# Column sums of V on Pool, the maxima of a key tile apart, reciprocals in four pieces, and the maxima's row behind the tile's P.V and sum rounds

## What was changed

In the masked layer, Pool adds the eight tiles of V into one tile of 128 x 512 (`vsum`, in the memory of `rz`) behind the first K step, and `CS` sums that tile over its partitions, with one matmul for each head instead of eight. In both layers, where a tile carries three units of maxima, the units stand before, between and behind the score rounds and the P.V rounds: one unit, a score round, one unit, a score round, P.V and sums, one unit. The transposed row (`mneg`) moves behind the tile's P.V and sum rounds, except in pair 5. The reciprocals of the masked layer are taken in four pieces of 128 columns instead of two of 256, so `norm` has seven parts instead of five, over seven tiles instead of five.

```diff
@@ -51,7 +51,7 @@
 
     units = lambda p: [("sm", p, h, t) for h in range(2) for t in range(TT)]
     ahead = [m for p in range(1, 6) for m in units(p)] + units(7)[:7] + units(6) + units(7)[7:]
-    norm_at = {n: (n,) for n in range(5)} if masked else {4: (0,)}
+    norm_at = {n: (n,) for n in range(7)} if masked else {4: (0,)}
     steps = []
     due = []
     for p in range(PAIRS):
@@ -76,26 +76,21 @@
                         steps.append(("load", "xk", k + 2))
             steps += [("st", p, kt, 0, c) for c in range(NC_)]
             misc = due
-            due = []
             rate = MAXIMA[p][kt]
-            for n in range(rate):
-                m = ahead.pop(0)
-                if n == 2:
-                    continue
-                steps.append(m)
-                if m[2:] == (1, TT - 1):
-                    due.append(("mneg", m[1]))
-            late = [m] if rate == 3 else []
+            units_ = [ahead.pop(0) for n in range(rate)]
+            due = [("mneg", m[1]) for m in units_ if m[2:] == (1, TT - 1)]
             parts = block_parts(masked, *before) if before[0] >= 0 else ()
             if not rate:
                 steps += [("pv", *before, part) for part in parts[:1]]
                 parts = parts[1:]
-            steps += [("st", p, kt, 1, c) for c in range(NC_)]
-            steps += misc
-            for m in late:
-                steps.append(m)
-                if m[2:] == (1, TT - 1):
-                    due.append(("mneg", m[1]))
+            if rate == 3:
+                steps += [units_[0], ("st", p, kt, 1, 0), units_[1], ("st", p, kt, 1, 1)]
+            else:
+                steps += units_ + [("st", p, kt, 1, c) for c in range(NC_)]
+            if p == 5:
+                steps += misc
+                misc = []
+            late = units_[2:]
             if masked and p == 0 and kt == 6:
                 steps.append(("RZ",))
             if not masked and p > 0 and kt == 2:
@@ -104,7 +99,7 @@
                 steps.append(("EX", kt - 5))
             if masked and nxt and p == 7:
                 steps += [("mask", kt), ("mload", kt + 2)]
-            steps += [("pv", *before, part) for part in parts]
+            steps += [("pv", *before, part) for part in parts] + late + misc
             if masked and kt not in DIRECT[p]:
                 steps.append(("add", p, kt))
             if p > 0 and kt in norm_at:
@@ -142,7 +137,7 @@
             steps += [m for n in range(TT) for m in (("mask", n), ("mload", n + 2))]
         else:
             steps += [("turn_in",), ("EX", 0), ("EX", 1)]
-    parts = range(5) if masked else range(1)
+    parts = range(7) if masked else range(1)
     tail = [[] for _ in range(TT)]
     if att:
         tail[0] += [] if masked else [("sel", PAIRS - 1)]
@@ -185,6 +180,7 @@
         more = after[:1] + [("split", "wq", 0), ("split", "wq", 1)] + after[1:]
         if masked:
             ks = [[("K", g, c)] for c in range(NC_) for g in range(KT)]
+            ks[0].append(("vsum",))
             for n, step in enumerate(more):
                 ks[n].append(step)
             ks[len(more) - 1] += [("load", "xq", 0), ("load", "xq", 1), ("mxload", 0), ("mxload", 1)] + store
@@ -300,7 +296,7 @@
             self.first, self.body = len(self.at[0]), len(self.at[1])
 
     loads = Chunks(lambda s: s[1] == "load")
-    pool_splits = Chunks(lambda s: s[1] == "split" and not fast(s[0], s[2]))
+    pool_splits = Chunks(lambda s: s[1] == "vsum" or (s[1] == "split" and not fast(s[0], s[2])))
     two_engine = lambda s: (s[1] == "split" and fast(s[0], s[2])) or s[1] == "xs" or (s[1] in ("K", "Q") and s[2] == 0)
     his = Chunks(lambda s: two_engine(s) or s[1] == "ct")
     los = Chunks(two_engine)
@@ -393,6 +389,7 @@
             vmean = sb("vmean", [P, KT])
             vm = sb("vm", [P, 2, KT, P], F32R, at=place["u"])
             rz = sb("rz", [P, D])
+            vsum = sb("vsum", [P, D], at=place["rz"])
         else:
             wsm_raw = sb("wsm_raw", [P, KT, 2 * H])
             wsm = sb("wsm", [P, 2, KT, 2 * H], F32R)
@@ -774,6 +771,19 @@
                         for h in range(2):
                             op(h)
                         pool.drain().then_inc(added, 1)
+                    elif kind == "vsum":
+                        for t in (TT - 2, TT - 1):
+                            half_emptied(pool, sec, ("V", t))
+                            alone(pool)
+                        if sec.att:
+                            half_emptied(pool, sec, ("out", TT - 1))
+                            alone(pool)
+                        rows_ = lambda t: v[:, t, :, :].rearrange("p h d -> p (h d)")
+                        pool.tensor_tensor(vsum[:, :], rows_(0), rows_(1), ALU.add)
+                        for t in range(2, TT):
+                            pool.drain()
+                            pool.tensor_tensor(vsum[:, :], vsum[:, :], rows_(t), ALU.add)
+                        pool.drain().then_inc(pool_split, 1)
                     elif kind == "bo":
                         pool.wait_ge(const_in, 16 * CONSTS)
                         pool.wait_ge(res_in, residuals.upto(sec, ("res",)) * 16)
@@ -940,10 +950,11 @@
                                                 eye[0:2 * H, 0:2 * H])
                     elif kind == "CS":
                         j = step[1]
+                        pe.wait_ge(pool_split, pool_splits.upto(sec, ("vsum",)))
                         for h in range(4):
-                            for t in range(TT):
-                                last = pe.matmul(bank[DH * h:DH * (h + 1), 0:1], v[:, t, 4 * j + h, :],
-                                                 ones[:, 0:1], start=(t == 0), stop=(t == TT - 1))
+                            a = DH * (4 * j + h)
+                            last = pe.matmul(bank[DH * h:DH * (h + 1), 0:1], vsum[:, a:a + DH], ones[:, 0:1],
+                                             start=True, stop=True)
                     elif kind == "out":
                         t = step[1]
                         if t == 0:
@@ -1354,12 +1365,12 @@
                             alone(dve)
                             dve.tensor_scalar(u[:, 1, :], acc[:, 1, :], 1e-30, None, ALU.max).then_inc(sums_taken, 1)
                             dve.drain()
-                        elif part < 3:
-                            some = u[:, 1, (part - 1) * CH // 2:part * CH // 2]
+                        elif part < 5:
+                            some = u[:, 1, (part - 1) * CH // 4:part * CH // 4]
                             dve.reciprocal(some, some)
                             dve.drain()
                         else:
-                            c = part - 3
+                            c = part - 5
                             a = 2 * DH * (p % 2)
                             rows_ = slice(2 * DH * c, 2 * DH * (c + 1))
                             last = dve.tensor_tensor(q_raw[a:a + 2 * DH, p // 2, c * CH:(c + 1) * CH], u[rows_, 0, :],
```

## The program it belongs to

```python
# layer 0, per batch and head
alignment = inner @ outer.T / sqrt(dh)
attn = softmax(alignment) * aperture[:, None] * expression[None, :]
attn = attn / (attn.sum(-1) + 1e-8)
out0 = rotate(attn @ v) @ Wout

# layer 1, per batch and head
scores = where(mask == 0, -1e9, q @ k.T / sqrt(32))
out1 = concat(softmax(scores) @ v) @ Wo.T + bo
# a query whose keys are all masked gets the mean of V's rows over the 1024 keys
```

## Where the time went without the edit

| | before |
|---|---|
| time, median of 3 | 4634.78 us (4632.2 to 4635.7) |
| profiled execution, time | 4627.98 us |
| profiled execution, span | 4625.9 us |
| TensorE matmul busy | 4153.1 us (90%) |
| VectorE busy | 2547.5 us (55%) |
| Pool busy | 1743.2 us (38%) |
| ScalarE busy | 1699.0 us (37%) |
| granted TensorE clock, mean | 0.952 |

### Profiler output for the unedited kernel

One profiled execution on the slowest core, in us unless ns is written; L12 is line 12 of the kernel. 1 busy time (PEld: TensorE's weight loads), 2 busy tenths in 40 slices (PEclk: granted clock), 3 DMA queues, 4 the chain that ended last, 5 costly groups with the idle time before them and its releaser, 6 DMA issues. The chain is left out here.

```text
span 4625.9 us, 66773 instructions
## 1 busy us (share of the span) xinstructions
PE 4153.1 (90%) x21492; PEld 2421.7 (52%) x21492; DVE 2547.5 (55%) x4031; ACT 1699.0 (37%) x3116; POOL 1743.2 (38%) x1232
## 2 busy tenths in 40 slices
PE   5899899989999984899989998999999499999998
PEld 3443643454365423644554355436543377777776
DVE  2564455346545633477557655755674455555554
ACT  1354154425534540244335433442344222222222
POOL 2213222412232112276427633762473244444443
PEclk9999999989999997899999999999999699999998
DMA  2221222132223204322332143224220400000000
GB/s 86 63 63 48 79 67 64 49 92 51 51 79 79 59 24 152 77 42 56 114 101 49 49 146 83 42 61 143 67 48 9 148 22 29 33 28 29 28 28 12
DMA packets 136667, 294.91 MB, mean 64 GB/s; under 512 B 19888, under 2 KB 38192, under 8 KB 136304
## 3 DMA queue, kind: packets, MB, share of 16 engines
q1 hardware_dynamic: 125808, 273.07, 21.9%
q10 hardware_dynamic: 10496, 17.31, 1.0%
HBM read 145.87 MB, written 43.25 MB: 41 GB/s over the span
## 5 line engine op out<-in xcount | busy, mean ns | idle before, releaser
L1103 ACT ACTIVATE probs<-half 128x512 f32<-128x512 f32 x2048 | 1112.7, 595 | 1013.7 <-PE half L907 465.7
L904 PE MATMUL half<-stack 97*128 97x512 f32 x2048 | 876.5, 492 | 64.3 <-ACT probs L1103 28.7
L1334 DVE TENSOR_REDUCE mx<-wide 128x1 f32<-128x1024 f32 x512 | 601.9, 1220 | 554.2 <-PE wide L865 547.7
L1330 DVE CUSTOM_DVE_ANT_0 wide<-wide,mask_q 128x1024 f32<-128x1024 f32 x512 | 617.6, 1248 | 279.0 <-PE wide L865 261.7
L865 PE MATMUL wide<-stack 96*128 96x512 f32 x2048 | 652.8, 434 | 90.1 <-DVE mx L1330 39.4
L904 PEld LDWEIGHTS half<-stack 97*128 97x128 f32 x2048 | 374.7, 194 | 675.3 <-ACT probs L1103 318.0
L769 POOL TENSOR_TENSOR psums<-psums,probs 128x1024 f32<-128x1024 f32 x232 | 550.0, 2390 | 157.6 <-ACT probs L1103 138.3
L1720 PE MATMUL work_e<-w_in_e,x_e 128*128 128x512 f32 x2304 | 573.7, 401 | 19.1 <-DVEq L1976 11.3
L848 PE MATMUL acc<-probs,v 128*32 128x512 f32 x4096 | 552.3, 609 | 3.0 <-ACT u L1072 3.0
L865 PEld LDWEIGHTS wide<-stack 96*128 96x128 f32 x2048 | 389.2, 197 | 215.3 <-DVE mx L1330 66.6
L1720 PEld LDWEIGHTS work_e<-w_in_e,x_e 128*128 128x128 f32 x2304 | 429.8, 191 | 120.8 <-issue 20.8
(11 more groups left out here) (235 smaller groups left out, 4753.5 us busy)
## 6 DMA issues: line engine op xcount, KB each, us to landing
stack<-qk SPq DMA_DIRECT2D x336, 256.0 KB, 4.9
y<-x SPq DMA_DIRECT2D x8, 2048.0 KB, 8.7
x<-y SPq DMA_DIRECT2D x8, 2048.0 KB, 7.6
x_t<-xts ACTq DMA_DIRECT2D x16, 1024.0 KB, 6.0
mstage<-mask SPq DMA_DIRECT2D x32, 512.0 KB, 4.4
mstage<-mask_t SPq DMA_DIRECT2D x32, 512.0 KB, 4.1
stage<-x_t SPq DMA_DIRECT2D x24, 512.0 KB, 3.7
stack<-first SPq DMA_DIRECT2D x48, 256.0 KB, 5.0
```

Of the source, the lines that this page charges most:

```text
L904: last = pe.matmul(bank[:, :], stack[0:3 * DH + 1, s, 2 + h, kt * P:(kt + 1) * P], stack[0:3 * DH + 1, s, h, c * CH:(c + 1) * CH], start=T ...
L1103: act.activation(probs[:, kt % 2 * 2 + h, c * CH:(c + 1) * CH], bank[:, :], ACT.Exp, scale=SCALE).then_inc(free, 1)
L1330: dve.tensor_tensor_reduce(bank[:, :], bank[:, :], mask_q[:, t, :], 1.0, -3e38, ALU.add, ALU.max, mx[:, p % 3, n:n + 1]).then_inc(free, 1)
L1334: dve.tensor_reduce(mx[:, p % 3, n:n + 1], bank[:, :], AX.X, ALU.max).then_inc(free, 1)
```

## Expected

TensorE, busy 90% of the span, was taken to set the time. V's sums -35, maxima apart -37 and the tail +5 made -67 us, so 4568 us, 8 in 10 between 4540 and 4604.

## Measured

The kernel needs nearly the same time, 0.41% less.

| | before | after |
|---|---|---|
| time, median of 6 runs each | 4631.98 us (4625.6 to 4635.7) | 4613.44 us (4609.86 to 4616.59) |
| ratio | | 0.9959, 95% interval 0.9947 to 0.9972 |
| profiled execution, span | 4625.9 us | 4610.7 us |
| granted TensorE clock, mean | 0.952 | 0.953 |

The account below looks back on a forecast made before the run.

Parts of the forecast that it names:

- V's sums: Column sums at masked sections' ends: 11.01 us shrink to an estimated 2.3, about 8.7 us saved in each of four, 35 us.
- Maxima apart: Tiles with three units of maxima: two thirds of 56 us of TensorE's waits for VectorE to empty banks saved, 37 us.
- The row's place: Transposed row of maxima moved behind P.V and sum rounds: the forecast's sum gave this move no term.
- Finer reciprocals: Masked layer's reciprocals in smaller pieces: said to help inside the 37 us for the maxima, no size of its own.
- The tail: V tiles' end: last products come two V tiles later, costing 1 to 2 us per section, 5 us in all.
- The way to slower: Alternating units and score rounds: TensorE waits 0.7 us for exponentials in 80 tiles, tail loses 32 us; 4688 us; slower: 0.04.

## Review

### Why the prediction missed the size

The main cause: two of the four parts are losses, and each gave back about 20 us. Moving the row of maxima behind P.V, done alone, took 4654.56 us against 4634.62, 19.9 us more; cutting the reciprocals into four pieces, done alone, took 4654.30 against 4635.29, 19.0 more. In the traces 10.2 us of the second loss lie in the expert layer, which neither part touches: 978.8 us instead of 968.6. Undone in the changed kernel, which took 4613.44 us, the one gave 4593.40 and the other 4590.07.

- **V's sums.** Forecast: 35 us saved in four section ends. Done alone: 34.8 us. The column sums fell from 11.0 to 1.2 us. One step was off: the forecast had the row's transfer there when TensorE comes to it, and little to come back. TensorE waited 4.72 us for it in one section of the changed kernel, and the gap from column sums to scores grew by 1.9 to 3.4 us in each. The sums themselves fell by 1 us more than forecast. These two steps make 29 us in the four ends of the changed kernel and 28 with the sums alone, so it is in part luck that 34.8 us came so near to 35. In the trace of the changed kernel the four ends are 28.7 us shorter, in that of the sums alone 32.2.
- **Maxima apart.** Forecast: 37 us, with the finer reciprocals inside. Done alone: 27.7 us. The mechanism was right: where a tile carries three units, the waits for the maxima fell from 30.2 to 13.1 us, and to 7.4 with the rest of the change. The term was too large: of 78.2 us of such waits 35.6 lie in the sections' openings, where 22 were assumed, and 12.4 in other tiles; 30 us could be won, not 56. With the units apart alone the waits fell by 19 us in all; where the rest of the 27.7 us lies is not shown.
- **The row's place.** The step that failed outright: the sum had no term for it. The forecast asked only what stands ahead of what on TensorE. The row also needs ScalarE for a copy, a wait on that copy and the issue of a DMA, 1.2 us together in one unmasked tile. Ahead of P.V, ScalarE has 2 us in which TensorE asks nothing of it. Behind P.V, the next tile's exponentials start 1.5 us behind their scores instead of 0.6, and that tile takes 4.9 us instead of 4.0 in the unmasked layer. Over the trace of the kernel with only this change, the tiles behind a row lose 29 us and the tiles of the row win back 9, which is the loss measured. In the kernel with only this change TensorE's wait for exponentials is 39.1 us in 107 cases, where it was 28.7 in 69.
- **Finer reciprocals.** This step failed in its sign. Forecast: a help inside the maxima's gain. Pair 5 did gain 10 us. But seven parts over seven tiles put the first product in front of the maxima of the tile that carries the row, and TensorE waited for VectorE there 16 times, 18.5 us in all, where it had waited 1.7. In the changed kernel, with the row behind P.V, 3.4 us of that wait are left. The largest share of what else the pieces cost there is an accident of place: undoing them gave 23 us, and of the 25.4 us between the two profiled executions 9.9 lie in the expert layer, where a small VectorE operation fell behind a Pool addition (5.4 us; below). The tiles of the masked layer make 4.6 us and the section ends with V's column sums 3.6; 7.4 us lie in the unmasked layer's tiles and ends, which the pieces do not touch, and are not explained by them.
- **The tail.** Forecast: 5 us lost as the products come later. With the four pieces alone the three ends grew by 4.6 us in the trace, close to the forecast. But there the first output matmul came 2.0 to 2.8 us later behind the last scores and the last one only 0.7 us later in two ends, and 0.1 earlier in the third, so most of that growth lies behind the output and the agreement is in part luck. In the changed kernel the first output matmul comes 1 to 2 us later, and the last one 0.1 us later in one end and earlier in the two others. What was missed lies in the expert layer: 7.4 us more in the changed kernel, with code and data as before, and 10.2 us with the four pieces alone.
- **The way to slower.** Forecast as the strongest rival: units and score rounds in turn make TensorE wait for exponentials in 80 tiles. With the units apart alone that wait went from 28.7 to 30.2 us. The rival named the right wait and the wrong part of the change.

One thing is worked out from traces and was not tried as a change of its own: how the 19 us of the pieces divide. In the trace of the pieces alone, whose span is 26 us longer, the masked tiles with the row add 15 us, the expert layer 10, the section ends 5, and pair 5 gives 10 back. The tiles of the unmasked layer, which the pieces do not touch, add 7, and the other masked tiles give back 5.

### What to carry to other kernels

When a step moves in a list that all engines share, follow it on each engine that takes part, and ask what that engine owes next: a step that is 0.4 us on TensorE was 1.2 us of ScalarE's time, free in one place and on the path two rounds later. Cutting an instruction finer spreads the work behind it over more slots too; look at what the last pieces now stand in front of. And a change of four parts wants four terms in the sum, each with a sign to be argued. Look at untouched stages too: 10 us of one part's loss lay in code that nobody had changed, half of it in one operation that fell behind another engine's.

### What the runs showed of the hardware

The same product on VectorE (64 x 512, two operands in SBUF) takes 0.69 us by itself; beside one of Pool's additions its time goes by which of the two began first. In the trace of the changed kernel 21 products without a Pool instruction beside them took 685 ns on the mean. 16 that began ahead of an addition took 688 ns, and the addition took 2.75 to 2.89 us, where most of its shape take 2.4. 27 that began behind one took 2170 ns, and each ended 543 to 553 ns after that addition; the other seven traces show the same, with 543 to 555 ns. The Trainium skill's page "SBUF — State Buffer", in "Who interferes with whom", says that a VectorE instruction with two SBUF inputs contends with a Pool instruction that reads SBUF; the traces agree. It is why the place of the products costs 2 us and not 0.7.

The expert layer, untouched, took 976.0 to 978.8 us in the three kernels with seven parts, and 966.1 to 969.6 us in the five others. In the traces of the three, a 128 x 16 operation that takes 234 ns took 1079 to 1176 ns in 6 of its 32 executions, twice in each of the loop's three rounds, at the same two places; in the five others none took over 300 ns. Timelines of one such place, with the four pieces alone and then in the kernel before:

```profile
3931.77 0.17 DVE L1962 RECIPROCAL small_e<-small_e 128x1 f32<-128x1 f32 x1
...
3932.21 1.28 POOL L1679 TENSOR_TENSOR x_e<-x_raw_e,x_e 128x512 fp32r<-128x512 f32 x1 [6.96 <-ACT x_e L1822]
3932.34 1.18 DVE L1964 TENSOR_SCALAR rw_e<-rw_e,small_e 128x16 f32<-128x16 f32 x1 [0.41 <-issue]
```

```profile
3913.23 0.16 DVE L1962 RECIPROCAL small_e<-small_e 128x1 f32<-128x1 f32 x1
...
3913.47 0.23 DVE L1964 TENSOR_SCALAR rw_e<-rw_e,small_e 128x16 f32<-128x16 f32 x1
3913.66 1.28 POOL L1679 TENSOR_TENSOR x_e<-x_raw_e,x_e 128x512 fp32r<-128x512 f32 x1 [6.96 <-ACT x_e L1822]
```

All 18 long cases began 0.13 to 0.23 us behind the start of a Pool addition and ended 28 to 32 ns after it. In all eight traces, every execution that began ahead of an addition and overlapped it took under 0.24 us. So the operation is slow where it comes behind the addition. What brought it there is a pause: ahead of each of the 18, VectorE idles some 0.33 to 0.37 us longer than in the five other kernels, for nothing that the profile shows. Laid beside the trace before, that of the pieces alone shows such pauses 128 of VectorE's recorded instructions apart, or a multiple of it, within each round of the layer's loop, and at other places than before. The six long cases make 5.4 us by themselves; how the rest of the 7 to 10 us comes about is not shown, nor what the pauses are, and no kernel was run to move the code alone. The Trainium skill's page "Runtime: NRT & Kernel Launch", in "Instruction fetch mechanics", says that an engine's instructions are fetched in blocks of 256 ahead of their execution; the pauses stand half as far apart, and no run here shows a fetch.

The granted clock of TensorE moved with the changes. Around V's column sums at the three ends of masked sections before the last, it stood at 1.2 GHz for 17.1 to 20.5 us before, and for 13.7 us in the changed kernel; in the first of them it fell, in the kernel before, while TensorE waited 4.2 us for VectorE. Over the whole profiled execution it stood there for 448 us before, 453 us with the row moved alone and 432 us in the changed kernel, and in the others for 402 us (two pieces put back) to 467 us (four pieces alone). Eleven executions of the kernel before went from 4623.9 us at a mean granted clock of 0.952 to 4645.7 us at 0.947. So part of the gains and losses here, least of all the row's, can be the clock's; no run parts the two.
